# A fused Mamba and mixture-of-experts layer on one core: extra TensorE products that nobody reads, in the lead, the first two rounds and the third slot of later ones

**Profiler page.** The page is one execution under the profiler, slowest core; times in us unless marked ns, Lnnn a source line. Parts: engine busy times, 40 slices in busy tenths (PEclk is TensorE's granted clock), DMA queues, the critical chain, the costliest instruction groups (busy, mean ns, idle before and its releaser), DMA issues.

```text
span 513.5 us, 8093 instructions
## 1 busy us (share of the span) xinstructions
PE 443.1 (86%) x2549; PEld 339.3 (66%) x2549; DVE 403.3 (79%) x827; ACT 410.3 (80%) x787; POOL 362.1 (71%) x405
## 2 busy tenths in 40 slices
PE   0769688699799979998899889978998998999996
PEld 0545244346568866886578667966797687888885
DVE  2456897697998899989997999899989759866331
ACT  2499778487999879986999699869896978876673
POOL 3456886968699489966797599769976865765121
PEclk9999989899999999998999999999999999999999
DMA  7643232044036321735056506650543253050000
GB/s 235 208 173 159 110 138 82 4 163 164 2 70 179 142 105 29 196 114 179 4 163 165 184 2 165 167 185 3 133 114 103 34 127 107 26 81 1 22 11 10
DMA packets 20235, 54.69 MB, mean 107 GB/s; under 512 B 1985, under 2 KB 13809, under 8 KB 15073
## 3 DMA queue, kind: packets, MB, share of 16 engines
q1 hardware_dynamic: 16640, 41.60, 22.4%
q0 software_dynamic: 3552, 12.58, 12.5%
HBM read 39.24 MB, written 2.36 MB: 81 GB/s over the span
## 4 chain that ended last, share of the span: by engine, by line
PE 46%; ACT 23%; DVE 17%; issue 8%; POOL 4%; SPq 1%; DMA 1%; POOLq 0%; DVEq 0%; ACTq 0%
PE pO L476 13%; PE pH L466 10%; ACT dA L547 6%; PE pG L401 6%; PE pG L422 5%; PE pG L430 4%; DVE hs L865 3%; ACT hm L599 2%; PE pH L444 2%; DVE pBC L753 2%; ACT L547 2%; PE pBC L433 2%; ACT xn L554 2%; POOL hC L993 2%; ACT L680 2%
## 5 line engine op out<-in xcount | busy, mean ns | idle before, releaser
L993 POOL TENSOR_TENSOR hC<-hs,hC 128x512 f32<-128x512 f32 (+1 forms) x144 | 172.6, 1216 | 51.7 <-DVE hs L865 51.6
L865 DVE TENSOR_TENSOR_SCAN hs<-dA,pBC 128x512 f32<-128x512 f32 (+1 forms) x128 | 146.2, 1142 | 0.3
L476 PEld LDWEIGHTS pO<-m2w,hm 128*128 128x128 f32 x1024 | 122.2, 192 | 12.9 <-issue 11.2
L476 PE MATMUL pO<-m2w,hm 128*128 128x128 f32 x1024 | 127.3, 276 | 2.1 <-ACT ym L567 1.5
L466 PE MATMUL pH<-x3T,m1wp 128*128 128x512 f32 (+1 forms) x432 | 112.2, 395 | 10.1 <-ACT hm L599 10.1
L753 DVE TENSOR_TENSOR pBC<-u,pBC 128x512 f32<-128x512 f32 (+1 forms) x144 | 90.1, 627 | 29.3 <-PE pBC L433 29.1
L599 ACT ACTIVATE hm<-pH 128x512 f32<-128x512 f32 (+1 forms) x144 | 72.5, 548 | 29.7 <-PE pH L466 28.4
L466 PEld LDWEIGHTS pH<-x3T,m1wp 128*128 128x128 f32 x432 | 73.9, 191 | 29.6 <-ACT hm L599 12.6
L547 ACT ACTIVATE dA<-delta,negA 128x512 f32<-128x512 f32 (+1 forms) x144 | 84.5, 667 | 0.2
L433 PE MATMUL pBC<-bc,sel 96*128 96x512 bf16 (+1 forms) x144 | 52.7, 368 | 21.9 <-DVE hs L865 20.3
L973 POOL TENSOR_TENSOR xs<-xs,ym 128x512 f32<-128x512 f32 (+1 forms) x36 | 44.6, 1239 | 29.3 <-DVE ym L837 29.3
(11 more groups left out here) (109 smaller groups left out, 643.6 us busy)
## 6 DMA issues: line engine op xcount, KB each, us to landing
hC<-crows SPq DMA_DIRECT2D x28, 1024.0 KB, 4.6
hC<-hC POOLq DMA_DIRECT2D x10, 1024.0 KB, 6.9
hC<-crows SPq DMA_DIRECT2D x8, 512.0 KB, 3.8
hC<-hC POOLq DMA_DIRECT2D x4, 512.0 KB, 5.2
out<-xs SPq DMA_DIRECT2D x7, 256.0 KB, 5.3
hid<-in_moe_w SPq DMA_DIRECT2D x1, 1024.0 KB, 6.3
m2w<-in_moe_w SPq DMA_DIRECT2D x1, 1024.0 KB, 6.8
xs<-in_x SPq DMA_DIRECT2D x2, 256.0 KB, 3.2
```

What stands on the lines that cost most here:

```text
L476: last = nc.tensor.matmul(tok(pO, j), hm[:, (e % 2) * FE + f, j * P:(j + 1) * P], m2w[:, e, f, :], start=(f == 0), stop=(f == FE - 1))
L865: nc.vector.tensor_tensor_scan(hs[:, n % R_H, 0:length(scan)], dA[:, n, 0:length(scan)], wide(B_bank(scan, n), scan), carry[:, n:n + 1] if ...
L993: nc.gpsimd.tensor_tensor(hC[:, n, 0:length(scan)], hs[:, n % R_H, 0:length(scan)], hC[:, n, 0:length(scan)], ALU.mult).then_inc(hC_done, 1)
```

**Old kernel.**

| what | value |
|---|---|
| median of three runs | 513.17 us |
| the profiled execution's own time | 515.29 us |
| its span in the profile | 513.5 us |
| TensorE (PE) busy | 443.1 us, 86% of the span |
| VectorE (DVE) busy | 403.3 us, 79% |
| ScalarE (ACT) busy | 410.3 us, 80% |
| GpSimd (POOL) busy | 362.1 us, 71% |
| mean granted TensorE clock | 0.985 of full speed |
| granted clock, 26 to 39 us and 39 to 52 us | 0.95 and 0.92 |
| granted clock, 65 to 78 us and 91 to 104 us | 0.87 and 0.87 |
| granted clock, 234 to 247 us | 0.87 |
| share of the chain that ended last | PE 46%, ACT 23%, DVE 17%, issue 8%, POOL 4% |

**Reference program.**

```python
def mamba(x):                          # x: (8, 512, 128)
    xin, z = split(x @ in_proj_w.T)
    xc = silu(causal_conv8(xin) + conv_b)
    dt, B, C = split(xc @ x_proj_w.T)  # 8, 16, 16
    delta = softplus(dt @ dt_proj_w.T + dt_proj_b)
    h = 0                              # (128 channels, 16 states)
    for t in range(512):
        h = h * exp(delta[t] * A) + delta[t] * B[t] * xc[t]
        y[t] = h @ C[t] + xc[t] * D_param
    return (y * silu(z)) @ out_proj_w.T

n = layernorm(x)
a = n + mamba(layernorm(n, ln1))
x = x + a + relu(layernorm(a, ln2) @ w1.T + b1) @ w2.T + b2
f = layernorm(x)
cw = top2(softmax(f @ router_w))       # normalised weights, 8 experts
x = x + sum(cw[e] * (silu(f @ w1[e]) @ w2[e]) for e in range(8))
```

**Change tried.**

`keep_busy` issues products of the same kind as `WARM`, into a given bank. Eight are put at slot 14 of the lead round, ahead of the second unit's conv; three into each slot from 2 to 15 of the rounds of units 0 and 1, behind the sum of the state and ahead of the slot's other products; five at slot 2 of each round that has both a scan and experts, ahead of that slot's broadcast and behind a wait for the last reader of the bank `pH[0]`. `WARM` itself writes `pO` now.

```diff
+FILL_LEAD, FILL_FIRST, FILL_ROUND = 8, 3, 5
...
+            def keep_busy(bank, count):
+
+                for k in range(count):
+                    nc.tensor.matmul(bank[:, :], convw[0][:, 0, :], convw[1][:, 0:4, :], start=True, stop=True)
+
             def body(i):
                 st = stages(i)
                 if i == 1:
                     pe.wait_ge(wb_loaded, 16 * BACK_LOADS)
                 for n in range(NS):
                     if i == LEAD and n == 8:
-                        for k in range(WARM):
-                            nc.tensor.matmul(pH[0][:, :], convw[0][:, 0, :], convw[1][:, 0:4, :], start=True, stop=True)
+                        keep_busy(pO, WARM)
+                    if i == LEAD and n == 14:
+                        keep_busy(pO, FILL_LEAD)
+                    if n == 2 and st[SCAN] is not None and st[EXPERT] is not None:
+                        if st[EXPERT] == 0:
+                            pe.wait_ge(ysum_done, 2)
+                        else:
+                            pe.wait_ge(silu_done, st[EXPERT] * NE * FE - 1)
+                        keep_busy(pH[0], FILL_ROUND)
                     for m in broadcasts_at(i, n):
                         b, m = state_at(st, m)
                         if b is not None:
                             broadcast_B(b, m)
                     sum_states(st, n)
+                    if st[SCAN] is not None and st[SCAN] < PE_SUMMED and n >= 2:
+                        keep_busy(pO, FILL_FIRST)
```

**Forecast.** It took the first two rounds' ends to be bounded by a chain of waits through TensorE, with TensorE idle at later rounds' third slots. 6.6 us added less 2.5 of clock made 4.1 us slower: 517.3 us, range 512.5 to 521.

**Effect.** Change in run time: +0.79%.

The changed kernel takes 518.80 us (median of six, 518.22 to 520.06), the kernel before beside it 513.45 us (six, 512.81 to 515.15). The ratio is 1.0079, 95% interval 1.0043 to 1.0115: slower by 0.4 to 1.2%, 4.1 us by the ratio and 5.4 us by the medians. The profiled execution took 518.77 us, with a span of 517.0 us.

What follows compares the result with a forecast made beforehand.

Steps and rivals of the forecast that it cites:

- That the loss is in the first two rounds, where TensorE is on the chain: First two scanning rounds: the chain of waits runs through TensorE at each round's end, so added products cost time there.
- 6.6 us added: First two rounds: slots 14 and 15 cost 1.5 us, slots 12 to 15 of the second 3.1, nearly full slots 2.
- Three products were priced at 0.77 us: TensorE's added products: twenty such took 5.11 us, so one is 0.256 us and three are 0.77.
- The step that counted slots: First two rounds: products are free in slots that wait for a scan, not where TensorE is on the chain; 6.6 us.
- 2 us were put on the slots ahead of bc: Slots ahead of bc in the first round and of the hidden layers in the second: nearly full, 2 us together.
- 2.5 us of clock back in the first rounds and the lead: First two rounds and lead: keeping the clock up returns 1.5 us in the second round, 1 in first and lead.
- The 1.5 us put on the second round: Second scanning round: keeping the clock up may return 1.5 us; the bc product had taken 1.70 us after an idle stretch.
- The 1 us put on the lead and the first round: Lead and first scanning round: keeping the clock up may return another 1 us.
- Later rounds, five fills inside a wait of 1.67 us, counted as nothing: Third slot of later rounds: five fit the wait, returning about 1.3 us or more where the clock fell; counted as nothing.
- a wait at each third slot: Later rounds: TensorE is idle at the third slot, 1.67 us before the broadcast at 234.35 us, so five products fit.

**Why the prediction was right, and which steps missed.**

The main cause: in the first two scanning rounds the unread products (fills) stand, in TensorE's fixed order, ahead of products on which the rest of the kernel waits. With all 84 of them left out and the rest of the change kept, the kernel took 512.78 us instead of 518.80. With only those 30 kept that nearly all fall into waits it took 513.26, with the other 54 it took 518.11. The place decides, not the number alone: the 30 cost 0.5 us, the 54 cost 5.3.

**That the loss is in the first two rounds, where TensorE is on the chain: right.** The forecast was 517.3 us with 512.5 to 521; measured 518.80. The changed kernel's chain of waits names the fills themselves, 15 threes in slots that the two rounds' ends wait for. Counted from the start of the `WARM` products, the sum that ends the second round comes at 103.48 us instead of 97.20.

**6.6 us added: somewhat too small, and not in its terms.** Three products were priced at 0.77 us, from twenty in 5.11 us. That divides by twenty a stretch whose first product starts 0.63 us ahead of the second and whose last one counts with its whole length of 0.39; from start to start the others are 0.23 us apart, and in the chain three take 0.69 us. The step that counted slots was too small: 2 us were put on the slots ahead of bc (the product that makes B and C) in the first round and of the hidden layers in the second, where the chain shows seven slots, 4.9 us; slot 13 of the first round and slot 2 of the second, 1.4 us, were not counted. Against that, a fill on the new chain is no pure loss, since it also fills time in which the old chain ran through other engines: 10.4 us on the chain became a net 6.0 us by the medians and 6.3 us by the profiles. With the 1.2 us of clock that came back (below) the fills cost about 7.5 us, an estimate in which what the clock returned within the first round is not told apart.

The Trainium skill, "TensorE: Matmul & The Clock Gate", section "Wait — 56ns, not 53.3ns?", gives 215.7 ns from start to start for 512 columns at the full clock. The trace, here of float32 products, is a little above it, 0.69 us for three, 0.23 us for one.

**2.5 us of clock back in the first rounds and the lead: the step that failed, by half.** The 1.5 us put on the second round came back as 1.2. With the lead and the third slot filled alone, the bc product and the first hidden layer behind it took 1.02 us each, against 1.70 and 1.92 before, and the time from the first round's sum to the second's fell from 44.59 to 43.41 us; in the changed kernel both took 1.02 us too. The 1 us put on the lead and the first round did not show. The lead's fills had the first sum of states start 1.3 us earlier after the `WARM` products (16.69 against 18.01 us), but the z products behind it wait for ScalarE and start at the same time after `WARM` as before (25.63 against 25.64 us). With the lead and the third slot filled alone the gain only made that wait longer, 2.87 us instead of 1.56; the clock fell behind it, to 0.80 between 52 and 65 us, the first round's sum came 1.1 us later, and that cancelled what the second round gained (97.15 against 97.20 us for both). In the changed kernel the gain was room for fills: without the lead's and the third slot's fills the same z products came 1.3 us later and without any wait. So the two rounds lost 6.3 us net where 4.1 were forecast.

**Later rounds, five fills inside a wait of 1.67 us, counted as nothing: sound in mechanism, too low in size.** The fills used the wait up to 0.50 us and moved nothing behind them, and the round whose clock fell before became 2.55 us shorter. Filling only the first rounds gave 523.10 us, 4.3 above the whole change; in the profiles 2.8 of that lie in later rounds, where two lost 2.5 and 1.5 us and the last one saved 1.2, and most of the rest is the missing fills of the lead. Filling only the lead and the third slot gave a ratio of 0.9949 (0.9919 to 0.9980), about 2.6 us faster; by the medians (512.78 us, and 514.82 for the kernel before as it ran beside it) it is 2.0. Against the profile of the kernel before, with its one costly fall, the later rounds pay back 1.4 us of the 6.3. How often the clock falls in a later round of the kernel before was not counted.

**Not forecast: the last round.** The forecast took a wait at each third slot. In the last round with a scan TensorE comes there late and the five fills lie on the chain, 1.2 us.

That the sum came out near is partly luck: the first two rounds lost 2.2 us more than forecast, and the later rounds, counted as nothing, gave part of it back.

**What to carry to other kernels.**

A product that nobody reads is free only where the engine would wait at that point of its order and the wait is at least as long as the product; behind a wait, and ahead of work that others wait for, it costs up to its full time (0.69 us for three here) even if the engine idles elsewhere in the round. What comes earlier is worth nothing either where the next product waits for another engine. Read that from the chain of waits slot by slot, and leave fills out of the slots in which the engine is on it. A higher granted clock is no aim in itself: the profiled execution of the change, at 1.000, took 518.77 us, and one at 0.978, without the first rounds' fills, 513.61.

**What the runs showed of the hardware.**

The granted clock's falls to the lower level (1.2 of 2.4 GHz) are not tied to one place. In the kernel before they lay at 65 to 78, 91 to 104 and 234 to 247 us, among others; TensorE's longest waits there were 2.62, 2.92 and 1.67 us. With the lead and the third slots filled, but not the first two rounds, the clock stood at the full level through the lead and fell after 52 us instead, behind a wait of 2.87 us, and it still fell in the first round that has experts, at 130 to 143 us (0.74). With all the fills the profiled execution shows no fall between the lead and the last stretch. Executions of the kernel before differ in it: their mean granted clock on one chip lay between 0.968 and 0.985.

The Trainium skill, "TensorE: Matmul & The Clock Gate", section "What's actually happening", says that the chip's watch on activity runs on freely and isn't set anew when a kernel starts, so that the same kernel can differ from run to run. The spread of those means agrees with it; that the free running is its cause was not tested here.
